# A first stage turned by VectorE, and adapters' A inside the last weight

### What does this kernel compute?

```python
def _L0_cond_ref(x, weight, adapter_ids):            # weight: 8 experts, 1024 x 1024
    w = weight[adapter_ids]
    return jnp.einsum('bsi,boi->bso', x, w)          # x: (32, 64, 1024)
def _L0_attn_ref(hidden_states, w_qkv, ...):         # 32 heads of 32, ALiBi, causal
    qkv = jnp.clip(jnp.einsum('bsd,ed->bse', hidden_states, w_qkv), -8, 8)
    ...                                              # layer norms of q and k, softmax, probs @ v
    return jnp.einsum('bsd,ed->bse', attn, w_out)
def _L0_cond2_ref(x, adapter_ids, base_weight, base_bias, lora_A_w, lora_B_w):
    result = jnp.einsum('bsd,od->bso', x, base_weight) + base_bias
    h = jnp.einsum('bsd,brd->bsr', x, lora_A_w[adapter_ids])              # rank 16
    return result + jnp.einsum('bsr,bor->bso', h, lora_B_w[adapter_ids])
def _L0_ffn_ref(hidden_states, W, b, A, B, gate_w, gate_b):
    out = hidden_states @ W.T + b
    ...                                              # top-1 gate picks r of (8, 16, 32, 64)
    return out + hidden_states @ A[:r].T @ B[:, :r].T
x = x + _L0_attn_ref(_L0_cond_ref(x, L0_cond_weight, itok_B_3_7), ...)
x = x + _L0_ffn_ref(_L0_cond2_ref(x, itok_B_6_15, ...), ...)
```

### What does the change do?

The finished quarter of the expert stage is turned by VectorE in squares of 32 x 32 straight into the tile that is stored, and the loads of Q, K and V put the squares in place (four transfers with pieces of 128 bytes for a tile, where one transfer with long rows was). TensorE's turn and ScalarE's copy go. From the third pass on the low parts of x of odd steps are GpSimd's. The freed bank is a fourth one for turned expert weights. In F, the two sequences' A are loaded in squares, turned by VectorE, split, and stand as 32 columns in front of the last weight, so that u comes out of the first part's products; it is masked and split by VectorE, turned by TensorE inside the second part's products, and the adapters' rows are added to parts 0 and 1 after part 1. The gated rows are turned after 22 of the third part's 24 products. Blocks of w_out and K's first block are loaded one earlier, and the attention biases are built in other tiles of Q and K.

```diff
-    cT_d = dram("cT_d", True)
+    cT_d = dram("cT_d", False)
...
-        w1_hi = sb("w1_hi", [P, KC, FW], F32R)
+        w1_hi = sb("w1_hi", [P, KC, FX], F32R)
...
-            return (xps[0], xps[1], wps[1])[g % 3]
+            return (xps[0], xps[1], wps[1], wps[0])[g % 4]
...
+                if i == STEPS - NT:
+                    load_w(K, 0)
...
-                if p == F:
-                    load_squares(act_raw[:, u, :, :].rearrange("p k n -> p (k n)"), turned_tile(tr_d[O], t), act_loaded[u])
+                if p in (Q, K, V, F):
+                    load_squares(act_raw[:, u, :, :].rearrange("p k n -> p (k n)"), turned_tile(act_src[p], t), act_loaded[u])
...
                 for s, n in enumerate(adapters):
-                    sp.dma_start(la_raw[s * RANK:(s + 1) * RANK, :],
-                                 lora_a[bass.ds(n, 1), :, :].rearrange("a r i -> (a r) i")).then_inc(la_loaded[s], 16)
+                    squares = lora_a[bass.ds(n, 1), :, :].rearrange("a r (k b j) -> b (a r) k j", b=NB, j=SQ)
+                    for b in range(NB):
+                        sp.dma_start(la_sq[b * SQ + s * RANK:b * SQ + (s + 1) * RANK, :, :], squares[b, :, :, :]).then_inc(la_loaded[s], 16)
...
-                load_w(p + 1, b)
+                if p == V:
+                    if not (isinstance(b, int) and b >= KC - 1):
+                        load_w(O, b + 1)
+                elif not (p == Q and isinstance(b, int) and b == 0):
+                    load_w(p + 1, b)
...
-            def turn_c(i):
-
-                u = i % 2
-                pe.wait_ge(c_ready[u], c_tiles(i) + 1)
-                pe.wait_ge(cT_ready[u], c_tiles(i) + 1)
-                pe.wait_ge(cT_ready[1 - u], c_tiles(i) + u + 1)
-                for ob in range(OB):
-                    last = nc.tensor.transpose(wps[0][:, u * QO + ob * P:u * QO + (ob + 1) * P], c_sum[:, u, ob * P:(ob + 1) * P], ident[:, :])
-                last.then_inc(c_turned[u], 1)
...
-            def lora_u(t, u):
-
-                pe.wait_ge(la_ready, t + 1)
-                if not (isinstance(t, int) and t == 0):
-                    pe.wait_ge(u_masked, t)
-                for k in range(KC):
-                    last = nc.tensor.matmul(xps[1][0:R2, 0:P], la_T[:, k, :], act_raw[:, u, k, :],
-                                            start=(k == 0), stop=(k == KC - 1))
-                last.then_inc(u_done, 1)
+            def turn_u(t, step):
+
+                if step == 6:
+                    pe.wait_ge(u_split, t + 1)
+                    nc.tensor.transpose(wps[1][:, P:2 * P], u_parts[:, :, :].rearrange("p a r -> p (a r)"), ident[:, :]).then_inc(uT_done, 1)
+
+            def turn_gated(t, step):
+
+                if step == 10:
+                    pe.wait_ge(a_ready, 2 * t + 2)
+                    nc.tensor.transpose(wps[1][:, 0:P], a_parts[:, :, :].rearrange("p a r -> p (a r)"), ident[:, :]).then_inc(aT_done, 1)
...
-                    products(F, u, c, acc3[c][:, 0:FCH], slice(c * FCH, (c + 1) * FCH), True)
+                    cols = last_cols(c)
+                    between = partial((nothing, turn_u, turn_gated)[c], t)
+                    last = products(F, u, c, acc3[c][:, 0:cols.stop - cols.start], cols, True, between)
                     if c == 0:
+                        last.then_inc(u_done, 1)
+                    if c == 1:
                         pe.wait_ge(u_ready, t + 1)
                         pe.wait_ge(gl_loaded[u], 64 * (i + 1))
...
+                        add_rows(0).then_inc(ag_done, 1)
+                    if c:
+                        add_rows(c)
...
+            def turn_c(i):
+
+                u = i % 2
+                dve.wait_ge(c_ready[u], c_tiles(i) + 1)
+                dve.wait_ge(cT_stored[u], 16 * c_tiles(i) + 1)
+                nc.vector.transpose(cT_sb[:, u, :], c_sum[:, u, :]).then_inc(c_turned[u], 1)
...
+            def split_a(t):
+
+                dve.wait_ge(la_hi_ready, t + 1)
+                nc.vector.tensor_tensor(w_lo[F][:, :, 0:R2], la_T[:, :, :], w_hi[F][:, :, 0:R2].bitcast(F32), ALU.subtract).then_inc(la_lo_ready, 1)
...
+                nc.vector.tensor_tensor(u_nat[:, :], acc[0][:, 0:R2], u_mask[:, :], ALU.mult).then_inc(u_masked, 1)
...
+            def x_lo(i):
+
+                pool.wait_ge(xs_hi_ready, i + 1)
+                if i == 2 * NT + 1:
+                    pool.wait_ge(xs_lo_ready[1], NT)
+                src = x_tr[:, i % 3, :, :].rearrange("p k (s n) -> p k s n", s=2)
+                nc.gpsimd.tensor_tensor(x_st[:, i % 3, :, :, 1, :], src, x_st[:, i % 3, :, :, 0, :].bitcast(F32), ALU.subtract).then_inc(xs_lo_ready[1], 1)
```

More of the change, by code:

```diff
@@ L58, in adaln_attention_ffn @@
     FW = D + AG
+    FX = R2 + FW
     LT = B * RANK // P
@@ L62, in adaln_attention_ffn @@
     COLUMN_TILES = {t: n for n, t in enumerate(t for t in range(GT) if t not in ADAPTER_TILES)}
-    assert S * 2 == P and FCH * 3 == D + AG and 4 * R2 == P and 2 * MAXR == P and NG == 4
+    assert R2 <= KC * P // 32 and HEADS <= KC * P // 32 and S * 2 == P and FCH * 3 == D + AG and 4 * R2 == P and 2 * MAXR == P and NG == 4
     assert OB == 2 and E * OB == NT and KC == 2 * HC
@@ L163, in adaln_attention_ffn @@
         bias_row = sb("bias_row", [P, FW])
-        over_tr = sb("over_tr", [P, 4 * D - 3 * FW])
+        u_nat = sb("u_nat", [P, R2])
+        u_parts = sb("u_parts", [P, 4, R2])
+        la_sq = sb("la_sq", [P, KC, SQ])
+        over_tr = sb("over_tr", [P, 4 * D - 3 * FW - 5 * R2 - KC * SQ])
         attn = ExitStack()
@@ L179, in adaln_attention_ffn @@
         gl_st = sb("gl_st", [P, 2, FW], F32R)
-        la_raw = sb("la_raw", [R2, D])
+        smax, ssum, u_mask = (ln_cols[:, n, :] for n in range(3))
+        rel = pT_sb[:, 0, 0, 0:S]
         q_in, k_in = (aux[:, n, :].rearrange("p (k n) -> p k n", k=KC) for n in range(2))
@@ L226, in adaln_attention_ffn @@
         ident_r_ready, comb_hi, g_stored = (sem(n) for n in ("ident_r_ready", "comb_hi", "g_stored"))
-        la_turned, la_ready = (sem(n) for n in ("la_turned", "la_ready"))
-        u_done, u_masked, u_step, u_ready = (sem(n) for n in ("u_done", "u_masked", "u_step", "u_ready"))
+        la_ready = sem("la_ready")
+        u_done, u_masked, u_step, u_split, uT_done, u_ready = (
+            sem(n) for n in ("u_done", "u_masked", "u_step", "u_split", "uT_done", "u_ready"))
+        la_hi_ready, la_lo_ready = sem("la_hi_ready"), sem("la_lo_ready")
         fb_turned, fb_hi_ready, fb_lo_ready = (sem(n) for n in ("fb_turned", "fb_hi_ready", "fb_lo_ready"))
@@ L349, in acts_in, with last_cols, last_part @@
             adapters = sum(t % 2 == u and t <= last for t in ADAPTER_TILES)
-            return 16 * (uses(p, i) + 1 + (P // RANK - 1) * adapters + ((NB - 1) * (i + 1) if p == F else 0))
+            return 16 * (uses(p, i) + 1 + (P // RANK - 1) * adapters + (NB - 1) * (PAIRS * 3 if p >= O else uses(p, i) + 1)
+                     + ((NB - 1) * (i + 1) if p == F else 0))
         def blocks(p, b):
             return KC * (p - 1) + b
+        def last_cols(c):
+            return slice(0, R2 + FCH) if c == 0 else slice(R2 + c * FCH, R2 + (c + 1) * FCH)
+        def last_part(c, first=0, end=FCH):
+            off = R2 if c == 0 else 0
+            return acc3[c][:, off + first:off + end]
         def nothing(*_):
@@ L490, in load_lora_a @@
                 adapters = [sp.value_load(ids_sb[0:1, bass.ds(B + 2 * t + s, 1)], min_val=0, max_val=N_LORA - 1) for s in range(2)]
-                if not (isinstance(t, int) and t == 0):
-                    sp.wait_ge(la_turned, t)
+                if isinstance(t, int) and t == 0:
+                    for w in range(2):
+                        sp.wait_ge(tr_stored[w], 16 * uses(O, PAIRS) + 1)
+                else:
+                    sp.wait_ge(la_ready, t)
                 for s, n in enumerate(adapters):
-                    sp.dma_start(la_raw[s * RANK:(s + 1) * RANK, :],
-                                 lora_a[bass.ds(n, 1), :, :].rearrange("a r i -> (a r) i")).then_inc(la_loaded[s], 16)
+                    squares = lora_a[bass.ds(n, 1), :, :].rearrange("a r (k b j) -> b (a r) k j", b=NB, j=SQ)
+                    for b in range(NB):
+                        sp.dma_start(la_sq[b * SQ + s * RANK:b * SQ + (s + 1) * RANK, :, :], squares[b, :, :, :]).then_inc(la_loaded[s], 16)
             def load_lora_rows(t, i, u):
@@ L577, in main_combine @@
                     store_lora(t - 1)
+                if t == GT - 3:
+                    load_lora_a(0)
                 if t == GT - 2:
                     spread_bias()
[L580 removed]
                     load_lora_rows(0, 0, 0)
@@ L871, in main_last, with add_rows @@
                 pe.wait_ge(act_lo_ready[u], uses(F, i) + 1)
+                pe.wait_ge(la_lo_ready, t + 1)
+                def add_rows(c):
+                    return nc.tensor.matmul(last_part(c), u_st[:, :], gl_st[:, 1 - u, c * FCH:(c + 1) * FCH],
```

(105 more changed lines are left out.)

107 lines of the change are left out of this document (31 added, 76 removed).

### What does the profiler show before the change?

How to read it: one execution, slowest core, us unless ns; L and a number is a source line. 1 busy time by engine, 2 the same in 40 slices (tenths; PEclk the granted TensorE clock), 3 DMA queues, 4 the chain that set the end, 5 groups by cost and what they waited for, 6 DMA issues and landing times.

```text
span 1679.1 us, 34381 instructions
## 1 busy us (share of the span) xinstructions
PE 1619.1 (96%) x11930; PEld 1429.3 (85%) x11930; DVE 1060.7 (63%) x1810; ACT 565.1 (34%) x989; POOL 388.0 (23%) x266
## 2 busy tenths in 40 slices
PE   7999899998999999999999999999999999999998
PEld 6999799996777777777777777878889999999998
DVE  6878688884988898896777776733333332334332
ACT  5676577772111111113554544411111211111100
POOL 0020213132221331252333332412222221111110
PEclk9999899999999999999999999999999999999999
DMA  8886877663344444436566654465555546434351
GB/s 283 253 282 217 187 228 232 224 216 95 100 125 116 112 111 125 121 92 126 126 128 120 121 118 101 103 188 172 156 163 117 129 104 120 107 101 121 88 122 52
DMA packets 477699, 243.51 MB, mean 145 GB/s; under 512 B 397340, under 2 KB 413724, under 8 KB 477092
## 3 DMA queue, kind: packets, MB, share of 16 engines
q1 hardware_dynamic: 477604, 242.22, 54.9%
HBM read 178.95 MB, written 63.20 MB: 144 GB/s over the span
## 4 chain that ended last, share of the span: by engine, by line
PE 82%; SPq 7%; DMA 5%; DVE 3%; issue 2%; ACT 2%; POOL 0%; ACTq 0%; DVEq 0%
PE acc L822 49%; PE acc L680 13%; PE wps L822 7%; SPq L383 3%; PE xps L659 2%; PE xps L919 2%; PE xps L752 2%; PE xps L807 2%; DMA x_in<-in_x 2%; DMA w_raw<-in_L_attn_w_out 1%; PE xps L796 1%; DMA cT_d<-cT_sb 1%; SPq L451 1%; PE wps L659 1%; SPq L377 1%
## 5 line engine op out<-in xcount | busy, mean ns | idle before, releaser
L822 PE MATMUL acc<-w_hi,act_hi 128*128 128x512 f32 (+1 forms) x1280 | 498.8, 390 | 14.0 <-DVE nat L1290 9.3
L822 PE MATMUL acc<-w_lo,act_hi 128*128 128x512 f32 (+1 forms) x1280 | 490.2, 383 | 0.0
L822 PE MATMUL acc<-w_hi,act_lo 128*128 128x512 f32 (+1 forms) x1280 | 490.2, 383 | 0.0
L1471 POOL TENSOR_TENSOR act_lo<-act_raw,act_hi 128x1024 fp32r<-128x1024 f32 x91 | 230.2, 2530 | 725.4 <-ACT act_hi L1010 725.4
L680 PE MATMUL acc<-wc,x_st 128*128 x2048 | 308.1, 297 | 1.7 <-DVE wc L1151 1.1
L822 PEld LDWEIGHTS acc<-w_hi,act_hi 128*128 128x128 f32 x1280 | 241.8, 189 | 69.9 <-DVE nat L1290 11.9
L822 PEld LDWEIGHTS acc<-w_hi,act_lo 128*128 128x128 f32 x1280 | 241.6, 189 | 46.4
L822 PEld LDWEIGHTS acc<-w_lo,act_hi 128*128 128x128 f32 x1280 | 242.2, 189 | 44.0
L680 PEld LDWEIGHTS acc<-wc,x_st 128*128 128x128 f32 x2048 | 268.6, 190 | 8.1 <-issue 4.1
L1465 POOL TENSOR_TENSOR c_sum<-c_sum,c_part 128x256 f32<-128x256 f32 x64 | 66.7, 1043 | 317.4 <-DVE c_sum L1180 317.4
L1010 ACT ACTIVATE act_hi<-act_raw 128x1024 fp32r<-128x1024 f32 x92 | 97.0, 1054 | 114.3 <-PE wps L896 67.0
(11 more groups left out here) (153 smaller groups left out, 2374.4 us busy)
## 6 DMA issues: line engine op xcount, KB each, us to landing
wc_raw<-in_L_cond_weight SPq DMA_DIRECT2D x128, 256.0 KB, 4.4
x_tr<-xT_d SPq DMA_DIRECT2D x96, 256.0 KB, 3.5
act_raw<-cT_d SPq DMA_DIRECT2D x48, 512.0 KB, 4.2
gl_st<-g_d SPq DMA_DIRECT2D x64, 136.5 KB, 2.7
x_in<-in_x SPq DMA_DIRECT2D x32, 256.0 KB, 4.5
xT_d<-x_tr SPq DMA_DIRECT2D x32, 256.0 KB, 4.2
cT_d<-cT_sb SPq DMA_DIRECT2D x64, 128.0 KB, 3.7
w_raw<-in_L_attn_w_qkv SPq DMA_DIRECT2D x64, 128.0 KB
```

What stands on the lines that cost most here:

```text
L822: last = nc.tensor.matmul(dst, a[:, u, k, :], w[:, k, cols], start=(k == 0 and n == 0), stop=(close and k == KC - 1 and n == 2))
L1471: nc.gpsimd.tensor_tensor(act_lo[:, u, :, :], act_raw[:, u, :, :], act_hi[:, u, :, :].bitcast(F32), ALU.subtract).then_inc(act_lo_ready[u], 1)
```

### What were the times without the change?

| | |
|---|---|
| time, median of 3 runs | 1682.18 us (1679.61 to 1683.71) |
| profiled execution, its own time | 1680.87 us |
| its span | 1679.1 us |
| TensorE busy | 1619.1 us (96%) |
| VectorE busy | 1060.7 us (63%) |
| ScalarE busy | 565.1 us (34%) |
| GpSimd busy | 388.0 us (23%) |
| DMA packets, moved | 477,699, 243.51 MB |
| VectorE, low part of x from DRAM (L1163) | 96 of 699 ns |
| VectorE, transpose of 128x1024 / 128x512 (L1265 / L1275) | 1246 / 703 ns |

### What did the forecast say?

The prediction took TensorE, busy 96% of the span, to bound the kernel. Its terms summed as 20 + 8 + 11 + 30 - 4 = 65 us, from 1682 to 1617 us, range 1600 to 1642.

### What happened to the run time?

The kernel now needs 2.4% less time.

The changed kernel took 1642.64 us (median of 4 runs, 1636.23 to 1644.18) beside 1682.95 us for the kernel before (4 runs, 1679.61 to 1684.38). The ratio is 0.9756, with a 95% interval of 0.9726 to 0.9786: about 40 us faster, 25 us short of the forecast 1617 us and 0.6 us above the upper end of its range. The profiled execution took 1644.18 us, the slowest of the four.

What follows compares the result with a forecast made beforehand.

Steps and rivals of the forecast that it cites:

- the turns of the finished quarters: Expert stage: 128 products in 25.0 us leave TensorE, of which 20 us count as won since records overlap.
- its idling before them: Expert stage: the 8.3 us that TensorE idled before the turns, for ScalarE's copies, are removed; 8 us in the sum.
- less 4 for DMA: Early expert-stage steps: faster steps meet DMA at a share of 0.85, so 4 us are taken back.
- VectorE's busy time (10 of 50 us free): Expert stage: VectorE has room; it gives up 48 low parts of 0.70 us for 64 turns of about 0.43.
- Loading w_out's blocks one ahead: V's stage: removes most of the 13.4 us that TensorE waited for w_out's blocks, say 11 us.
- Net 1.85 us a tile: Last stage: 2.6 us a tile saved on adapters' A and u, less added TensorE work; 30 us in all.
- the gate's choice on VectorE: Last stage: the gates fit, 3.2 us from adapters' rows to last a_parts against 3.6 for 22 third-part products.
- the way to the other side: Q, K, V: 197,000 more 128-byte packets delay activations 2 us a tile, 96 us, giving 1713 us; slower had chance 0.04.

### Why the forecast had the side right and the size wrong

**The outcome.** The kernel became faster, as forecast, by 40 us and not by 65. It won in the last stage (30.7 us between its first and last output store) and in V's stage (14.8 us); the expert stage became 17 us longer, from 385.7 to 402.8 us at Q's first product. The forecast counted on 24 us won there: 20 for the turns of the finished quarters that TensorE no longer makes, 8 for its idling before them, less 4 for DMA. That term is the step that failed, and its main cause is a wait that moved: TensorE stood 25.6 us for sums that VectorE made late, because VectorE stood for stores. The total is nearer than this term by luck: 4.3 us between Q's first product and the first attention store, 4.1 us between the last attention store and the first output store, and 3.8 us more in V's stage than counted were won without being forecast. No run shows what won the 4.3 and the 4.1 us.

**First reason: the turn of c cost TensorE a third of its records.** The forecast took 20 of the 25.0 us that the turns' records add up to, 0.39 us for each of 64. The timeline of the kernel before shows them pipelined with the products:

```profile
273.12 0.38 PE L669 MATMUL wps<-ident,c_sum 128*128 128x128 f32 x2
...
273.26 1.30 PE L680 MATMUL acc<-wc,x_st 128*128 x8
```

The next products start 0.14 us after the turn does. Over 64 turns that is 9 us. With the new waits mostly taken away (four buffers, and Q's first loads spread over eight steps) Q's first product came at 380.2 us, against 388.3 us with the whole first stage put back as before: 8.1 us, the measured worth of taking the turn from TensorE. It is all busy time (353.7 against 361.7 us). The 8 us of idling were not won even then: TensorE was idle for 26.5 us there and for 26.6 us with the first stage put back, since waits for c_sum and for x took the place of the wait for ScalarE. The Trainium skill, "TensorE: Matmul & The Clock Gate", Part 4, gives about 275 ns for one bf16 transpose of 128x128 in one kernel. The 278 ns of this trace, in f32, agree with that; they are the length of a record, not the time that the next product waits.

**Second reason: a wait moved to an engine that cannot afford it.** Two buffers take the turned quarters, and each may be written only when the store of the tile two before has landed. Before, ScalarE waited for that, 16.3 us in all, and TensorE stood for 8.3 of them. Now VectorE waits, 36.1 us in all, and the sums that empty TensorE's banks stand behind it in the same order: TensorE stood for 25.6 us. The store itself is late where the queue of transfers is busy with many small ones: eight loads in squares, 8.5 us, put off one store, and TensorE was idle for 6.4 us. (Its longest stop, 7.6 us, stood behind small loads that the kernel before has too; there it stopped for 6.4 us.) With four buffers instead of two VectorE's wait vanished, TensorE's fell to 12.3 us and the time to a ratio of 0.9683; with the whole first stage as before it was 0.9677, against 0.9756 for the change. So the first-stage part of the change costs 13 us as it stands, and four buffers alone give 12 of them back. That is the main cause of the shortfall, and it is shown. In the traces, the forecast would have had Q begin at 361.7 us (385.7 less 24) and it began at 402.8: 22.6 of these 41.1 us went when four buffers and the spread loads took most of the waits away (380.2 us), and the other 18.5 are what the turn and the idling before it were not worth. The forecast had set VectorE's busy time (10 of 50 us free) against the added work, and found room; it did not ask what the engine would wait for in between.

**Third: V's stage, near in size, but for more than the forecast saw.** Loading w_out's blocks one ahead was to win 11 of the 13.4 us that TensorE waited for them; V won 14.8 us. But the changed kernel would wait longer without it: with the loads in squares and without the loads ahead, TensorE waited 24.7 us, the granted clock was 0.93 to 0.97 in each of V's seven windows of 50 us, and the kernel took 1676.2 us, a ratio of 0.9994. The loads ahead are worth 2.4% in the changed kernel, all that it wins. V was not delayed by the squares themselves once they were there: 283.0 us from first to last store with squares and with long rows alike. Before V's first store the squares do cost: from Q's first product to it the changed kernel takes 407.8 us, four buffers and spread loads 405.3, and long rows put back 401.8. The Trainium skill, "DMA: Bandwidth & Descriptors", Specifications, wants 512 bytes or more in a transfer for line rate. The traces go the same way, though no run here shows where the limit lies: with 210,000 more packets and the same 243.5 MB the queue's transfers took 61.3% of the engines' time instead of 54.9%.

**Fourth: the last stage, right.** Net 1.85 us a tile was forecast, 30 us in all, from taking the adapters' A and u off TensorE's own products; 30.7 us over 15 tiles, 2.05 each, was measured. The forecast needed the gate's choice on VectorE to be done before TensorE turns the gated rows. It is, as a tile of the kernel after shows:

```profile
1491.24 0.23 DVE L1440 TENSOR_TENSOR a_parts<-a_msk,a_parts 128x64 fp32r<-128x64 f32 x1
...
1492.48 0.27 PE L753 MATMUL wps<-ident,a_parts 128*128 128x128 f32 x1
...
1492.86 0.28 ACT L1077 ACTIVATE aT_st<-wps 128x128 fp32r<-128x128 f32 x1 [3.10 <-PE wps L753]
1492.91 0.33 PE L863 MATMUL wps<-gl_st,u_st 128*128 128x364 f32 x1
...
1493.19 0.40 PE L886 MATMUL acc<-wg_hi,aT_st 128*128 128x296 f32 x1
```

The gated rows were ready 1.0 us before their turn (1491.47 to 1492.48). Their copy ended at 1493.14, and the product that needs it began at 1493.19, 0.28 after the one before, where 0.16 is the pace: 0.12 us a tile not hidden.

**What the forecast named as the way to the other side** was 2 us a tile in Q, K and V, 96 us, from activations that the extra packets delay. It did not come in this size: from Q's first product to the first attention store the changed kernel is 4.3 us shorter than the kernel before and 6.0 us longer than the one with long rows put back. Without the loads of w_out ahead V lost as much, 34.9 us over 15 tiles, but there TensorE waited for w_out and not for activations.

**What stays open.** Whether GpSimd's half of the low parts makes the stores later: with all of them on VectorE, one trace had Q begin 12.7 us earlier, but the ratio, 0.9767 (0.9741 to 0.9793), was no better. Whether four buffers and spread loads beat the first stage of the kernel before in the end: Q begins 8.1 us earlier, but the ratios are 0.9678 and 0.9677.

### What carries over to other kernels?

Cost an instruction on a pipelined engine by the distance from its start to the next start, not by its record. When work moves to another engine, carry its waits along in the sum: list what it waits for, and what stands behind it on the new engine. Here a wait that cost TensorE 8.3 us while ScalarE stood for it cost 25.6 us once VectorE did, and two more buffers gave back 12 of the 13 us lost. When transfers become many and small, look for the loads that share their queue, and start those one step ahead.

### What did the runs show of the hardware?

The cost of a wait on TensorE was more than the wait: without w_out ahead it waited 24.7 us in V, V became 34.9 us longer, and the granted clock of six of its seven windows fell from 1.00 to 0.93 or 0.97, part of each at 1.2 GHz after a stop of up to 4.3 us; the turns of w_out that followed these stops took 421 ns in the median there, and 272 in the changed kernel. A load in squares of 128 KB took the issuing queue about 1.06 us when eight were issued together in the expert stage (8.48 us), and 0.62 us in the median of all 192; a load in long rows of four times the size took about 0.42 us (two in 0.83 us, kernel before). VectorE turned 128x256 in 0.44 us, near the 0.43 estimated from 1246 and 703 ns for the larger ones.
